# Local transformer on seven PSUM banks: where turned probabilities and turned keys are put, and two operations moved

## The edit

The turned keys go to bank 2 (with values and context), the turned probabilities to bank 6 (with the turned queries), and bank 7 is no longer used here. The waits follow: the queries' transposes wait for the probabilities of the step before to be copied out, the first half of the probabilities waits until the queries are copied out, and the keys' transposes wait until values and context are copied out. Two operations move in their engine's order. TensorE weighs the values ahead of the turned probabilities and of `up` instead of behind them. VectorE copies the context ahead of the keys instead of behind the keys and `measure`.

```diff
--- before.py
+++ after.py
@@ -597,9 +597,9 @@
 
     QK = [ps[:, i, :].rearrange("p (h d) -> p h d", d=HD1) for i in range(2)]
     QT = ps[:, 6, :].rearrange("p (n q) -> p n q", n=PAIRS)
-    KT = ps[:, 6, :].rearrange("p (n t) -> p n t", n=PAIRS)
+    KT = ps[:, 2, :].rearrange("p (n t) -> p n t", n=PAIRS)
     SCORES = ps[:, 4:6, 0:4 * KEYS].rearrange("p b (n k) -> p b n k", n=4)
-    PT = ps[0:KEYS, 7, :].rearrange("p (n q) -> p n q", n=4)
+    PT = ps[0:KEYS, 6, :].rearrange("p (n q) -> p n q", n=4)
     V, CT, OUT, WIDE = ps[:, 2, :], ps[:, 2, :], ps[:, 4, 4 * KEYS:4 * KEYS + P], ps[:, 3, :]
     WIDE_CHUNKS = ps[:, 3, 0:3 * P].rearrange("p (c t) -> p c t", c=3)
     cen, sq, normal = (m.slab(8)[:, P * n:P * n + P] for n in range(3))
@@ -714,17 +714,20 @@
                         pe.wait_ge(unit_normed, 2 * u - 1 + i)
                     nc.tensor.matmul(ps[:, i, :], tokens, w(layer, name, 512 * half, 512), start=True, stop=True).then_inc(qk_product, 1)
 
-            def turn_queries(u):
+            def turn_queries(i, u):
                 pe.wait_ge(q_roped, u + 1)
-                if u >= 1:
-                    pe.wait_ge(kT_copied, u)
+                if begun(i - 5) >= 1:
+                    pe.wait_ge(pT_copied, 2 * begun(i - 5))
                 for c in range(PAIRS):
                     last = nc.tensor.transpose(ps[:, 6, c * P:c * P + P], roped[:, 2 * c:2 * c + 2, :], m.ident)
                 last.then_inc(qT_product, 1)
 
-            def turn_keys(u):
+            def turn_keys(i, u):
                 pe.wait_ge(k_roped, u + 1)
-                pe.wait_ge(qT_copied, u + 1)
+                if begun(i - 4) >= 1:
+                    pe.wait_ge(v_copied, begun(i - 4))
+                if begun(i - 5) >= 1:
+                    pe.wait_ge(context_copied, begun(i - 5))
                 for c in range(PAIRS):
                     last = nc.tensor.transpose(KT[:, c, :], roped[:, 8 + 2 * c:10 + 2 * c, :], m.ident)
                 last.then_inc(kT_product, 1)
@@ -732,6 +735,7 @@
             def values(i, u):
                 t, half = place(u)
 
+                pe.wait_ge(kT_copied, begun(i - 2))
                 if begun(i - 5) >= 1:
                     pe.wait_ge(context_copied, begun(i - 5))
                 tokens = stream[:, t * P:t * P + P]
@@ -755,12 +759,14 @@
                                                 start=True, stop=True)
                 last.then_inc(score_product, 1)
 
-            def turn_probs(u, part):
+            def turn_probs(i, u, part):
                 pe.wait_ge(probs_ready, 2 * u + part + 1)
+                if part == 0:
+                    pe.wait_ge(qT_copied, begun(i - 2))
                 if u >= 1 or part:
                     pe.wait_ge(pT_copied, 2 * u + part)
                 for n in range(4):
-                    last = nc.tensor.transpose(ps[0:KEYS, 7, n * P:n * P + P], probs[u % 2][part][:, n, :], m.ident)
+                    last = nc.tensor.transpose(ps[0:KEYS, 6, n * P:n * P + P], probs[u % 2][part][:, n, :], m.ident)
                 last.then_inc(pT_product, 1)
 
             def weigh(i, u):
@@ -768,6 +774,7 @@
                 pe.wait_ge(moved[u % 4], moves(u))
 
                 pe.wait_ge(v_copied, begun(i - 4))
+                pe.wait_ge(kT_copied, begun(i - 3))
                 if u >= 1:
                     pe.wait_ge(context_copied, u)
                 for n in range(GROUPED):
@@ -838,23 +845,23 @@
                 if (f := forward_at(i, 1)) is not None:
                     variance(f)
                 if (u := unit_at(i - 2)) is not None:
-                    turn_queries(u)
+                    turn_queries(i, u)
+                if (u := unit_at(i - 5)) is not None:
+                    weigh(i, u)
                 if (u := unit_at(i - 4)) is not None:
-                    turn_probs(u, 0)
+                    turn_probs(i, u, 0)
                 if (f := forward_at(i, 3)) is not None:
                     up(f)
-                if (u := unit_at(i - 5)) is not None:
-                    weigh(i, u)
                 if (f := forward_at(i, 2)) is not None:
                     up_gate(f)
                 if (u := unit_at(i - 2)) is not None:
-                    turn_keys(u)
+                    turn_keys(i, u)
                 if (f := forward_at(i, 0)) is not None:
                     project_out(i, 2 * f + 1)
                 if (f := forward_at(i, 3)) is not None:
                     down(f)
                 if (u := unit_at(i - 4)) is not None:
-                    turn_probs(u, 1)
+                    turn_probs(i, u, 1)
                 if (u := unit_at(i - 2)) is not None:
                     score(i, u)
                 if (f := forward_at(i, 1)) is not None:
@@ -1105,12 +1112,12 @@
                     gated(f)
                 if (u := unit_at(i - 3)) is not None:
                     find_maxima(u)
+                if (u := unit_at(i - 5)) is not None:
+                    copy_context(u)
                 if (u := unit_at(i - 2)) is not None:
                     copy_keys(u)
                 if i in event_of:
                     measure(i)
-                if (u := unit_at(i - 5)) is not None:
-                    copy_context(u)
                 if i in event_of:
                     refine(i)
                 if (f := forward_at(i, 3)) is not None:
```

## The computation

```python
def local_attention(q, k, v):            # windows of 32 tokens
    bk2, bv2 = (look(bk), look(bv))      # own window and the one before: 64 keys
    ...
    sim = jnp.einsum('bhwie,bhwje->bhwij', bq, bk2) * QK_SCALE
    sim = jnp.where(mask, -jnp.finfo(sim.dtype).max, sim)
    attn = jax.nn.softmax(sim, -1)
    out = jnp.einsum('bhwij,bhwje->bhwie', attn, bv2)

def attn_layer(x, Wqkv, qs, ksc, Wo):
    q, k, v = jnp.split(x @ Wqkv, 3, axis=-1)
    ...
    q = l2norm(q) * qs
    k = l2norm(k) * ksc
    q = q * cos * scale + rotate_half(q) * sin * scale
    k = k * cos * inv + rotate_half(k) * sin * inv
    return local_attention(q, k, v) @ Wo

def ffn_layer(x, g, bln, W1, b1, W2, b2):
    ...                                  # layer norm into xn
    a, gate = jnp.split(xn @ W1 + b1, 2, -1)
    return a * jax.nn.gelu(gate, approximate=False) @ W2 + b2

for i in range(DEPTH):                   # 6 layers
    x = attn_layer(shift_tokens(x), ...) + x
    x = ffn_layer(shift_tokens(x), ...) + x
```

## Baseline

| | |
|---|---|
| median of 3 runs | 1398.38 us (1395.32 to 1403.23) |
| the profiled execution: its own time, its span | 1388.01 us, 1386.2 us |
| spans of the eight cores | 1379.3 to 1386.2 us |
| PE, DVE, ACT, POOL busy, share of the span | 75%, 67%, 52%, 46% |
| mean granted TensorE clock by core | 0.779 to 0.790 of full speed |

### Profiler output for the unedited kernel

One profiled execution on the slowest core, in us unless ns is written; L12 is line 12 of the kernel. 1 busy time (PEld: TensorE's weight loads), 2 busy tenths in 40 slices (PEclk: granted clock), 3 DMA queues, 4 the chain that ended last, 5 costly groups with the idle time before them and its releaser, 6 DMA issues. The chain is left out here.

```text
span 1386.2 us, 22830 instructions; the slowest of 8 cores (1379.3 to 1386.2 us)
## 1 busy us (share of the span) xinstructions
PE 1036.8 (75%) x7552; PEld 665.0 (48%) x7552; DVE 927.5 (67%) x2294; ACT 719.6 (52%) x1951; POOL 639.7 (46%) x525
## 2 busy tenths in 40 slices
PE   5368878878877878877687686777777766688765
PEld 2125656655655656556535354533333333555434
DVE  3669689689788887886234352499999999132112
ACT  2247777687677687777321122255554555234322
POOL 0457458376466565574023131068888888200000
PEclk9679999999999999999555656655565665587777
DMA  4013103112131132011030000300000000000000
GB/s 142 0 50 107 56 11 109 53 63 69 41 95 37 41 96 64 19 37 47 1 125 1 0 0 1 104 1 1 1 1 1 1 1 1 1 0 0 1 0 5
DMA packets 15381, 47.94 MB, mean 35 GB/s; under 512 B 2592, under 2 KB 2976, under 8 KB 14112
## 3 DMA queue, kind: packets, MB, share of 16 engines
q1 hardware_dynamic: 15264, 46.48, 10.8%
HBM read 28.25 MB, written 0.13 MB: 20 GB/s over the span
## 5 line engine op out<-in xcount | busy, mean ns | idle before, releaser
L1137 POOL TENSOR_TENSOR slabs<-slabs 128x384 f32<-128x384 f32 x96 | 98.5, 1047 | 169.1 <-DVE slabs L969 169.1
L93 POOL TENSOR_TENSOR slabs<-slabs,constants 128x2 f32<-128x2 f32 (+2 forms) x29 | 22.1, 766 | 318.0 <-DVE slabs L159 152.2
L1994 POOL TENSOR_SCALAR slabs<-slabs 128x512 f32<-128x512 f32 x64 | 126.0, 1969 | 70.7 <-DVE slabs L1963 70.7
L1151 POOL TENSOR_TENSOR slabs<-slabs 128x512 f32<-128x512 f32 x96 | 123.0, 1309 | 40.3 <-DVE slabs L1030 18.6
L1151 POOL TENSOR_TENSOR slabs<-slabs,weights 128x512 f32<-128x512 f32 x96 | 123.3, 1313 | 36.4 <-DVE slabs L1030 19.2
L916 ACT ACTIVATE slabs<-slabs 128x96 f32<-128x96 f32 x384 | 137.9, 362 | 3.0 <-DVE slabs L1044 2.8
L1805 PE MATMUL psum<-constants,slabs 128*128 128x128 f32 x288 | 71.0, 397 | 77.8 <-POOL slabs L1997 75.0
L1805 PEld LDWEIGHTS psum<-constants,slabs 128*128 128x128 f32 x288 | 46.8, 199 | 115.1 <-POOL slabs L1997 106.9
L1963 DVE MAX8 slabs<-annex 128x8 f32<-128x272 f32 x256 | 98.9, 426 | 0.0
L763 PE MATMUL psum<-constants,slabs 128*96 128x128 f32 x384 | 61.5, 284 | 49.8 <-POOL slabs L1137 30.9
L1997 POOL TENSOR_TENSOR slabs<-slabs 128x512 f32<-128x512 f32 x64 | 81.3, 1270 | 5.3
(11 more groups left out here) (476 smaller groups left out, 2618.5 us busy)
## 6 DMA issues: line engine op xcount, KB each, us to landing
slabs<-slabs SPq DMA_DIRECT2D x48, 192.0 KB, 2.6
slabs<-F1A SPq DMA_DIRECT2D x3, 2176.0 KB, 10.3
annex<-F1A SPq DMA_DIRECT2D x3, 2176.0 KB, 10.3
slabs<-slabs SPq DMA_DIRECT2D x48, 128.0 KB, 2.5
slabs<-S SPq DMA_DIRECT2D x4, 645.0 KB, 8.3
slabs<-slabs SPq DMA_DIRECT2D x36, 64.0 KB, 2.3
weights<-M SPq DMA_DIRECT2D x1, 2216.0 KB, 15.5
slabs<-F1F SPq DMA_DIRECT2D x3, 580.5 KB, 4.9
```

Source lines behind the costliest of these rows:

```text
L1137: nc.gpsimd.tensor_tensor(own, own, scale, ALU.mult).then_inc(probs_ready, 1)
L1151: nc.gpsimd.tensor_tensor(out[:, at, :], normed[u % 2][:, side, :, :], table, ALU.mult).then_inc(rope_done, 1)
L1994: nc.gpsimd.tensor_scalar(kept[n % 2], scores[slot], tops[:, slot, TOPK - 1:TOPK], None, ALU.is_ge).then_inc(kept_ready, 1)
```

## Expected

VectorE was taken to set the pace in most local transformer steps. Per layer, three stalls of 0.85 us, 0.4 for the residual and 0.5 for later products, less 1.0, gave about 2.4 us, 14 us over six layers: 1412 us, range 1394 to 1428.

## On the chip

New time over old: 1.0277, so slower.

The changed kernel takes 1435.28 us (median of 4 runs, 1431.72 to 1442.79), the kernel before 1396.85 us beside it: a ratio of 1.0277, 95% interval 1.022 to 1.0333. It is slower by 38 us. 1412 us had been predicted, with 1428 us as the upper end.

The account below looks back on a forecast made before the run.

Parts of the forecast that it names:

- the step at 414 us: Local transformer step where VectorE's largest values, keys' copy and context's copy follow with hardly a gap; VectorE sets the pace.
- three exposed steps of a layer: Local transformer steps where VectorE's stall for the keys' transposes is not hidden, 0.85 us each.
- its way to a faster kernel: Weighing in GpSimd's shadow relieves TensorE and ScalarE, small operations absorb the stall: 1 us a layer gained, 1392 us, chance 0.15.
- 0.4 us a layer for the residual: From the seventh unit's step, output projection (1.95 us) stands behind keys' transposes; residual waits perhaps 0.2 us more a step.
- a gain of 1.0 us a layer: Weighing during GpSimd's probabilities brings gate product, gelu and exponentials forward some 0.6 us in one or two steps a layer.
- 0.5 us of later products: Per layer, for later `up` and gate products; where `up` stood before the weighing, it comes up to 1.15 us later.
- The wait for ScalarE's exponentials as a cover: In about two steps a layer VectorE waits at the reciprocal, 25.6 us over 33 units; the new stall hides there.

## Review

### Why the prediction had the direction and missed the size

The change made the kernel 38 us slower (1396.85 to 1435.28 us, ratio 1.0277, interval 1.022 to 1.0333), where 1412 us had been predicted. Nearly all of it, 35.7 us, lies in the local transformer (552.3 to 588.0 us between its first and its last masking of scores). The cause is threefold: VectorE's new order (14.0 us of the local transformer when it was changed alone), TensorE's clock, which fell behind the new wait for the keys' transposes (12.0 us, which came back when TensorE was kept busy), and TensorE's new order (7.9 us alone). Below, the 11 steps of a layer are counted from 1.

1. **VectorE's new order: put at nothing, and it costs 14 us.** The prediction took the copy of the context as a piece of work that can stand anywhere, and read the step at 414 us as copies with hardly a gap between. The copy had stood between two small operations on the norms, `measure` and `refine`, whose 16 columns take 0.16 to 0.18 us when GpSimd rests; in that very step they took 0.62 and 0.71 us. In steps 6 and 7 of a layer GpSimd multiplies by the rotary tables, four operations of 1.24 us in a row, and each of the two small operations ends about 0.03 us behind the end of an operation of GpSimd. The copy, which reads PSUM, ran in that wait. With the copy moved away and nothing else changed, the local transformer took 14.0 us more (2.3 us a layer) and the kernel 1404.2 us (ratio 1.0079, interval 1.0057 to 1.01): step 6 went from 8.49 to 9.72 us, step 7 from 8.99 to 10.21 us, one operation of GpSimd each. That fits the Trainium skill, "SBUF — State Buffer", section "SBUF: two separate sides": VectorE and GpSimd share a pair of ports under an exclusive lock, which a VectorE operation with two SBUF inputs needs against a GpSimd operation that reads SBUF, and the one that comes second blocks until the other's instruction is over. The trace agrees, with `measure` lasting from 429.09 to 430.33 us beside a GpSimd operation from 429.02 to 430.30 us. No run took GpSimd's work away: the cost is shown by the run, the reason for it by these times alone.

2. **The new wait for the keys' transposes: its size was right, its effect was not.** The prediction put 0.85 us of idle VectorE into three exposed steps of a layer. The trace has 0.81 us in step 6. But there it costs nothing of its own: it only stands in the time that the small operations would have lost to GpSimd anyway. Step 6 takes 9.75 us with the wait and, with the keys in a free bank and so without the wait, 9.72 us. Step 7 takes 10.21 us without it, and 10.22 us with it once the clock is restored (point 3). The prediction had this absorption by the small operations, but only in its way to a faster kernel. That its 2.55 us a layer for this term lie near the 2.45 us that VectorE's order costs in steps 6 and 7 is chance. With the keys in the free bank VectorE's wait for them was down from 27.9 to 1.5 us and no projection was slow in steps 7 and 9, and still the kernel took 1423.14 us (ratio 1.0209), and its local transformer only 6.2 us less than the changed kernel's, as other steps grew, step 8 by 0.8 us (core 5).

3. **TensorE's clock: 0.4 us a layer for the residual, and it is 2 us.** The prediction gave the output projection 1.95 us, as before, and 0.2 us a step for its lateness. In the changed kernel TensorE idles 1.93 us in step 7 and 2.20 us in step 9 before the keys' transposes. Behind that the granted clock is 0.55 of full speed over the 3.3 us of the projection, near the lower of its two levels, 1.2 GHz. The output projection takes 3.4 us, and the residual (the addition of its result) on VectorE waits for it: 25.0 us in all, where it was 6.3 us. That was shown by giving TensorE more to do. With five useless products in the gap, the projections took 1.95 us again and the local transformer took 12.0 us less; the kernel took 1416.18 us (ratio 1.0199, interval 1.0124 to 1.0275). That an idle TensorE is granted half its clock is also what the Trainium skill says in "TensorE: Matmul & The Clock Gate", section "What's actually happening". The length of the gap right ahead doesn't settle here whether the clock falls. In the changed kernel 82 of the 96 projections of steps 7 and 9 were slow. With the probabilities in a bank of their own, those of step 7 had up to 2.02 us of idle TensorE ahead, and 42 of 48 took 1.95 us. With the weighing put back, 30 of 48 were slow in step 7 behind 0.9 to 1.2 us, and only 17 of 48 in step 9 behind 2.20 us.

4. **TensorE's new order: counted as a gain of 1.0 us a layer against 0.5 us of later products, and it is a loss of 1.3 us.** The part that was foreseen is there: the weighing fills a wait for GpSimd, and with that move alone step 9 falls by 0.45 us. But from step 10 of a layer to step 2 of the next, `up` now stands behind the weighing and behind ScalarE's copy of the values, for which the weighing waits. With the move alone VectorE's wait for `up` grew from 10.4 to 29.0 us, these steps took 2.3 us more, the local transformer 7.9 us more, and the kernel 1402.73 us (ratio 1.0055, interval 1.0018 to 1.0092).

5. **The wait for ScalarE's exponentials as a cover: it gave way, as was said.** VectorE's wait for them at the reciprocal fell from 30.9 to 10.0 us, so up to some 21 us of the new waits can have been hidden in it.

6. **The bank that queries and probabilities share: rightly left out of the sum.** With the probabilities in a bank of their own the kernel took 1430.5 us (ratio 1.0261, interval 1.024 to 1.0283), which can't be told from the changed kernel.

The three parts, 14.0, 12.0 and 7.9 us, add up to 33.9 of 35.7 us, though each was taken in another setting and they need not add exactly. In part they don't: VectorE's order alone lengthened step 8 as well, from 7.61 to 8.43 us, which the changed kernel's 7.41 us does not show. In steps 6 and 7 they do: 1.26 and 2.29 us more in the changed kernel (core 5), where VectorE's order alone made 1.23 and 1.22 us, and the clock 1.06 us of step 7. Both moves and the shared bank of the probabilities, without the keys' new bank, cost 29.5 us of the local transformer, more than the 21.9 us of the moves one by one. The mean granted clock over it was 0.948 in that kernel (cores 4 to 7), against 0.966 before, 0.959 with VectorE's move alone and 0.948 with TensorE's; what makes up the rest was not tested. What made the changed kernel with the weighing put back some 15 us faster by the ratios, when only 3.8 us of it lie in the local transformer, stays open.

### What to carry to other kernels

A gap in an engine's timeline isn't its price: look at what the engine's next operations wait for, and count the time to the event that releases them, not the gap. Before an operation is moved, ask what it covers where it stands; a copy out of PSUM between two small SBUF operations may be hiding GpSimd's work. And where a wait leaves TensorE idle ahead of a long product, price that product at half the clock as well (here 3.4 us in place of 1.95 us): it came to that in 82 of 96 places, but with the probabilities in a bank of their own in only 6 of 48 in step 7.

### What the hardware showed that was not expected

- Two operations of 16 columns, 0.17 us each beside an idle GpSimd, took 1.24 and 1.19 us beside a busy one. Over the whole kernel `measure` and `refine` were busy 56.9 us before and 76.5 us with the one copy moved (core 1); nothing on them had changed.
- Behind idle stretches of 1.93 and 2.20 us TensorE's granted clock was about half over the next product in most of steps 7 and 9. With products put into these gaps, and 0.5 to 1.1 us of idle time left, it was full in all of them. But a gap of 2.02 us at the same place, in the kernel with the probabilities in their own bank, mostly left it full, and gaps of 0.9 to 1.2 us with the weighing put back came before a slow projection in 30 of 48 places.
